# The second normalisation of each expert moved one tick later in a software-pipelined transformer kernel

## Chip, cores and metric

One core of a Trainium2 chip runs the whole program. The time is device microseconds of one execution; a kernel's time is the median of several executions, and the profile shows one execution of its own.

## What is computed

Sixty-four images and texts become sequences of 193 tokens of 128 features (class token, 64 patches, 128 text tokens), pass one attention layer that picks its keys through 64 landmark segments, and then eight experts, each with its own attention and a feed-forward part, gated to two experts per token:

```python
def _expert(x, Wqkv, bqkv, Wo, bo, g1, be1, W1, bf1, W2, bf2, g2, be2):
    ...
    ctx = jnp.einsum('bhqk,bhkd->bhqd', attn, v).transpose(0, 2, 1, 3).reshape(b, s, d)
    ctx = ctx @ Wo.T + bo
    x = _layernorm(x + ctx, g1, be1)
    h = jax.nn.gelu(x @ W1.T + bf1, approximate=False)
    h = jax.nn.gelu(h @ W2.T + bf2, approximate=False)
    return _layernorm(x + h, g2, be2)
h = h + _L0_attn_ref(_layernorm(h, axis=-1), L0_attn_w_qkv, L0_attn_w_proj, L0_attn_b_proj)
h = h + _L0_ffn_ref(_layernorm(h, axis=-1), ...)
```

The change touches the two layer normalisations of an expert, called the first (after its attention) and the second (after its feed-forward part).

## The kernel before

The images go in eight units of eight. Text tokens of one class are alike, so an image has 70 distinct tokens, a unit 560, held as 128 features by 560 tokens in two halves of 280 columns.

For each unit there are eight bodies, zero to seven, one per expert. Body `e` is a software pipeline that is written out by hand for each engine: it does the attention of expert `e`, the first normalisation and the feed-forward part of expert `e-1`, the second normalisation of expert `e-2`, the projections of expert `e+1`, and between them slices of the landmark attention of the next unit (`landmarks(c, e, t)`, t = 0 to 16, the "ticks") or, in bodies six and seven, of the patch embedding (L644) of the unit after that. Each engine runs its own list in the order in which it is written; engines meet at semaphores alone. So the place of a call in the list of an engine is its place in time, and whatever waits holds all that stands behind it on that engine.

The attention of an expert goes image by image, 0 to 7, through three engines. `shifted_scores` (TensorE, L569, four matmuls into `pS`) needs the weights of the image before; `weights` (ScalarE, an exponential from `pS` into `pt`, L1027); `weigh_values` (TensorE, L582, into `pC`) needs these weights and the sums of the image before; `sums` (VectorE, L1396, `pC` into `cxd`).

The first normalisation: `residual1` and `square1` (VectorE, L1407 and L1411), `variance1` (TensorE, L497 into `pB` from `r`), `log_variance` and `inverse_root` (ScalarE, `r<-pB,epsc` and `r<-r`, all ScalarE operations having line L1027), `norm1` (VectorE, L1416), whose result is what `first` (L624, the feed-forward products) reads.

The second: `centre2` (TensorE, L497 into `pA` from `z`), the square (ScalarE, `r<-pA`), `keep_centred2` (VectorE, L1425, `c<-pA`; it waits until the square has read `pA`), `variance2` (TensorE, L497 into `pA` from `r`; it waits for the square and for L1425), `log_variance` (ScalarE, `r<-pA,epsc`), `inverse_root`, and later a scaling on GpSimd (L1267) and `norm2` (L1429). Since `pA` is taken, `first` waits for that logarithm (`after_second_norm`).

In bodies two to five, the "pair bodies", the landmark slices of ticks 3 to 8 finish a pair of images of the next unit. The odd image of the pair goes like this: an exponential at tick 4 (ScalarE, `probs<-probs`), the weighting and its sum at tick 5 (`lm_denominators`, VectorE, L1474, L1476, L1478), a scaling on GpSimd (`norm`, L1249), and at tick 6 TensorE turns the result over (`lm_probs_main`, L700), which waits for GpSimd. The even image's copies are at ticks 3 and 4 (`probs_t<-pL`), its values at tick 5 (L712, then ScalarE `lmcx<-pL`).

Other users of `pA` come at fixed bodies (`large_a0`, `large_a1`); `after_a0` makes `centre2` wait until they have been read: the gate's scores in body seven, the landmark values in body one (`lmv`, L1589), the output rows in body two (`htok`).

Of the kernel before, what the change touches and what calls it, by code (L numbers as in the profile page):

```python
# [82 lines left out]
def build(nc, x_in, xt_in, xr_in, const_in, shared_in, tokw_in, eatt_in, effn_in, outw_in, hidw_in, hidb_in, out):  # L83
    with ExitStack() as ctx:
# [407 lines left out]
        def _(pe):  # L492
# [121 lines left out]
            def variance1(c, f):  # L614
                pe.wait_ge(sq1_ready, c.by(E) + f + 1)
                over_halves(pB, cc("J"), sq1[:, :]).then_inc(var1_done, 1)
# [220 lines left out]
            def has_a1(c, e):  # L837
                return e in (0, 6) and c.unit(1)
# [61 lines left out]
            def body(c, e):  # L900
                att, nxt, ffn, norm2 = c.expert(e), c.expert(e + 1), c.expert(e - 1), c.expert(e - 2)
                if att:
                    shifted_scores(c, e, 0)
                if nxt:
                    project_k(c, e + 1)
                landmarks(c, e, 0)
                if nxt:
                    project_q(c, e + 1)
                if att:
                    shifted_scores(c, e, 1)  # L910
                    weigh_values(c, e, 0)
                landmarks(c, e, 1)
                if ffn:
                    project_out(c, e, e - 1)
                if att:
                    shifted_scores(c, e, 2)
                    weigh_values(c, e, 1)
                large_a0(c, e)
                landmarks(c, e, 2)
                if att:  # L920
                    shifted_scores(c, e, 3)
                    weigh_values(c, e, 2)
                if norm2:
                    after_a0(c, e)
                    centre2(c, e - 2)
                landmarks(c, e, 3)
                if ffn:
                    variance1(c, e - 1)
                if att:
                    shifted_scores(c, e, 4)  # L930
                    weigh_values(c, e, 3)
                landmarks(c, e, 4)
                if norm2:
                    variance2(c, e - 2)
                if att:
                    shifted_scores(c, e, 5)
                    weigh_values(c, e, 4)
                landmarks(c, e, 5)
                if att:
                    shifted_scores(c, e, 6)  # L940
                    weigh_values(c, e, 5)
                if has_a1(c, e):
                    after_second_norm(c, e)
                    large_a1(c, e)
                landmarks(c, e, 6)
                if has_b0(c, e):
                    if ffn:
                        pe.wait_ge(log1_ready, c.by(E) + e)
                    large_b0(c, e)
                if att:  # L950
                    shifted_scores(c, e, 7)
                    weigh_values(c, e, 6)
                landmarks(c, e, 7)
                if ffn:
                    pe.wait_ge(s_effn[(e - 1) % 2], c.by(64) + ((e - 1) // 2 + 1) * 16)
                    pe.wait_ge(x1_ready, c.by(E) + e)
                    if has_a1(c, e):
                        after_a1(c, e)
                    else:
                        after_second_norm(c, e)  # L960
                    first(c, e - 1, 0, 0)
                    first(c, e - 1, 0, 1)
                if att:
                    weigh_values(c, e, 7)
                if nxt:
                    maxima(c, e + 1, 0)
                landmarks(c, e, 8)
                for t in range(9, 15):
                    k, hf = (t - 9) // 2, (t - 9) % 2
                    if nxt:  # L970
                        maxima(c, e + 1, t - 8)
                    if ffn:
                        if t == 9:
                            pe.wait_ge(log1_ready, c.by(E) + e)
                            after_b0(c, e)
                        second(c, e - 1, k, hf)
                        first(c, e - 1, k + 1, hf)
                    if nxt and t == 13:
                        maxima_by_row(c, e + 1, 0)
                    landmarks(c, e, t)  # L980
                if nxt:
                    maxima(c, e + 1, 7)
                if ffn:
                    second(c, e - 1, 3, 0)
                    second(c, e - 1, 3, 1)
                if nxt:
                    maxima_by_row(c, e + 1, 1)
                landmarks(c, e, 15)
                if nxt:
                    project_v(c, e + 1)  # L990
                large_b1(c, e)
                landmarks(c, e, 16)
# [32 lines left out]
        def _(act):  # L1025
# [139 lines left out]
            def body(c, e):  # L1165
                att, nxt, ffn, norm2 = c.expert(e), c.expert(e + 1), c.expert(e - 1), c.expert(e - 2)
                if att:
                    if e == 0:
                        act.wait_ge(lncount_ready, c.u + 1)
                    weights(c, e, 0)  # L1170
                if nxt:
                    high_k(c, e + 1)
                landmarks(c, e, 0)
                if nxt:
                    high_q(c, e + 1)
                if att:
                    weights(c, e, 1)
                landmarks(c, e, 1)
                if att:
                    weights(c, e, 2)  # L1180
                landmarks(c, e, 2)
                if att:
                    weights(c, e, 3)
                if norm2:
                    act.wait_ge(centred2_done, c.by(E) + e - 1)
                    A(halves(sq2[:, :]), pAu, ACT.Square).then_inc(sq2_ready, 1)
                landmarks(c, e, 3)
                if att:
                    weights(c, e, 4)
                landmarks(c, e, 4)  # L1190
                if ffn:
                    log_variance(pBu, ln1, var1_done, log1_ready, c.by(E) + e)
                if att:
                    weights(c, e, 5)
                if ffn:
                    inverse_root(ln1, rs1, log1_ready, rstd1_ready, c.by(E) + e)
                landmarks(c, e, 5)
                if att:
                    weights(c, e, 6)
                if norm2:  # L1200
                    log_variance(pAu, ln2, var2_done, log2_ready, c.by(E) + e - 1)
                landmarks(c, e, 6)
                if att:
                    weights(c, e, 7)
                if norm2:
                    inverse_root(ln2, rs2, log2_ready, rstd2_ready, c.by(E) + e - 1)
                landmarks(c, e, 7)
                if ffn:
                    act.preload_act_table_set(GELU)
                    act.wait_ge(s_effn[(e - 1) % 2], c.by(64) + ((e - 1) // 2 + 1) * 16)  # L1210
                    gelu(c, e - 1, 0, 0)
                    gelu(c, e - 1, 0, 1)
                landmarks(c, e, 8)
                for t in range(9, 15):
                    if ffn:
                        gelu(c, e - 1, (t - 9) // 2 + 1, (t - 9) % 2)
                    landmarks(c, e, t)
                if ffn:
                    act.wait_ge(second_done, c.by(E) + e)
                    A(halves(z[:, :]), pBu, ACT.Gelu, bias=ef(e - 1, "bf2")).then_inc(z_ready, 1)  # L1220
                landmarks(c, e, 15)
                if ffn:
                    act.preload_act_table_set(LN_EXP)
                landmarks(c, e, 16)
                if att:
                    denominators(c, e)
                if e == E - 1 and c.unit(1):
                    act.wait_ge(class_counts_ready, c.u + 2)
                    A(lncount[:, 1, :], lncount[:, 0, :], ACT.Ln).then_inc(lncount_ready, 1)
# [82 lines left out]
        def _(dve):  # L1312
# [322 lines left out]
            def body(c, e):  # L1635
# [17 lines left out]
                if att:  # L1653
                    sums(c, e, 2)
                landmarks(c, e, 2)
                if second:
                    keep_centred2(c, e - 2)
                landmarks(c, e, 3)
                if att:
                    sums(c, e, 3)  # L1660
                landmarks(c, e, 4)
                if att:
                    sums(c, e, 4)
                landmarks(c, e, 5)
                if att:
                    sums(c, e, 5)
                if ffn:
                    norm1(c, e - 1)
                landmarks(c, e, 6)
                if att:  # L1670
                    sums(c, e, 6)
# [96 lines left out]
```

## Time and profile before

| | |
|---|---|
| Median of 3 runs | 2698.62 us (2695.64 to 2708.23) |
| Profiled execution | 2701.39 us, span 2699.3 us |
| TensorE matmul busy | 2308.1 us, 86% of the span |
| VectorE, ScalarE, GpSimd busy | 57%, 52%, 15% |
| One unit in the middle (1336.46 to 1647.11 us) | 310.65 us, TensorE busy 279.19 us, granted clock 0.99 |
| Chain that ended last | TensorE 56%, issue 14%, VectorE 10%, ScalarE 7%, GpSimd 3% |

The page gives TensorE as busy nearly everywhere, so the kernel's time is TensorE's work plus its waits; a change in the order of the work shows itself in the waits. In a timeline a row is one instruction or a few alike in a row: start, duration, engine, line, operation, output and inputs, and in brackets the idle time of the engine ahead of it and what ended it.

### The profile page before, as it was taken

What the parts mean: (1) busy time and instruction counts of PE and PEld (TensorE: products, weight loads), DVE (VectorE), ACT (ScalarE), POOL (GpSimd) and SP (SyncE); (2) the same over time, 40 slices, a digit from 0 to 9 for tenths busy, and PEclk for the clock granted to TensorE, in tenths of its full rate; (3) what the DMA queues carried; (4) which work ended last, traced back from release to release, by engine and by line L of the source; (5) the groups of instructions that cost most, each with busy time, mean ns of one, the idle gap of its engine ahead of it and who ended that gap; (6) DMA issues with size and microseconds to landing.
All of it is one profiled execution on the core that took longest, in us unless ns stands there. A gap on an engine that the chain in (4) does not pass through costs nothing.

```text
span 2699.3 us, 63198 instructions
## 1 busy us (share of the span) xinstructions
PE 2308.1 (86%) x24320; PEld 1754.5 (65%) x24320; DVE 1530.9 (57%) x4076; ACT 1409.3 (52%) x2393; POOL 407.1 (15%) x332
## 2 busy tenths in 40 slices
PE   2756888998889888998889988998889988888986
PEld 2634666676667666676667666676667766666664
DVE  4133566555665566555665556655665656655562
ACT  0021355655565556645565556555655555655664
POOL 0021022101220022001210122101121112200111
PEclk9856899999999999999999999999999999999998
DMA  3201332344234433344334343344333433334432
GB/s 101 82 1 53 107 110 82 121 128 136 84 109 138 124 99 108 112 124 129 105 92 127 112 127 104 106 123 137 93 96 107 136 92 103 96 110 133 137 118 58
DMA packets 189927, 287.49 MB, mean 107 GB/s; under 512 B 30232, under 2 KB 133720, under 8 KB 189256
## 3 DMA queue, kind: packets, MB, share of 16 engines
q1 hardware_dynamic: 189624, 283.33, 34.7%
q8 instruction: 205, 3.36, 0.5%
q14 instruction: 98, 0.80, 0.1%
HBM read 202.78 MB, written 80.44 MB: 105 GB/s over the span
## 4 chain that ended last, share of the span: by engine, by line
PE 56%; issue 14%; DVE 10%; ACT 7%; POOL 3%; DMA 1%; SPq 1%; DVEq 0%; ACTq 0%; POOLq 0%
PE pB L628 8%; PE pA L624 8%; PE pS L547 5%; PE pL L644 5%; PE pB L497 5%; PE pA L497 4%; PE pA L502 4%; PE pC L582 3%; PE pL L673 3%; PE pS L569 2%; DVE routed L1454 2%; PE pL L666 2%; ACT pt L1027 2%; POOL probs L1249 2%; DVE mx L1384 2%
## 5 line engine op out<-in xcount | busy, mean ns | idle before, releaser
L1384 DVE TENSOR_REDUCE mx<-pS 70x4 f32<-70x280 f32 x1024 | 410.0, 440 | 191.2 <-PE pS L547 184.0
L1027 ACT ACTIVATE pt<-pS,lncount 70x560 f32<-70x560 f32 x512 | 368.7, 720 | 209.4 <-PE pS L569 199.8
L1027 ACT ACTIVATE g<-pA,bf1c 128x280 f32<-128x280 f32 x512 | 245.7, 492 | 441.9 <-PE pA L624 441.1
L628 PE MATMUL pB<-g,effn 128*128 128x280 f32 x1024 | 352.4, 436 | 4.8 <-ACT g L1027 2.8
L1396 DVE COPY cxd<-pC 128x140 f32<-128x140 f32 x512 | 153.5, 300 | 314.5 <-PE pC L582 313.4
L624 PE MATMUL pA<-y,effn 128*128 128x280 f32 x1024 | 320.6, 405 | 1.2 <-DVE y L1416 1.0
L547 PEld LDWEIGHTS pS<-ks,qs 127*70 127x70 f16 x4096 | 207.1, 115 | 98.3 <-DVE mx L1384 35.7
L547 PE MATMUL pS<-ks,qs 127*70 127x70 f16 x4096 | 248.0, 202 | 20.7 <-DVE mx L1384 9.3
L569 PE MATMUL pS<-qs,ks 128*70 128x140 f16 x2048 | 215.5, 227 | 41.9 <-ACT pt L1027 32.8
L569 PEld LDWEIGHTS pS<-qs,ks 128*70 128x70 f16 x2048 | 162.1, 112 | 126.3 <-ACT pt L1027 64.5
L582 PE MATMUL pC<-pt,vtok 128*32 128x70 f32 x8192 | 232.2, 231 | 9.0 <-DVE cxd L1396 8.1
L1267 POOL TENSOR_TENSOR r<-r,grow 128x560 f32<-128x560 f32 x64 | 87.8, 1371 | 904.5 <-ACT r L1027 904.5
L624 PEld LDWEIGHTS pA<-y,effn 128*128 128x128 f32 x1024 | 191.8, 191 | 46.5 <-issue 2.1
L582 PEld LDWEIGHTS pC<-pt,vtok 128*32 128x32 f32 x8192 | 145.3, 109 | 80.2 <-issue 38.1
L644 PE MATMUL pL<-patches,tokw 112*128 112x256 f32 x672 | 189.9, 401 | 1.1 <-DVE hA L1435 0.7
L628 PEld LDWEIGHTS pB<-g,effn 128*128 128x128 f32 x1024 | 160.0, 192 | 18.2 <-issue 7.0
L1262 POOL TENSOR_SCALAR chosen<-routed 112x320 bf16<-112x320 f32 x64 | 93.0, 1452 | 437.1 <-DVE routed L1454 437.1
L644 PEld LDWEIGHTS pL<-patches,tokw 112*128 112x128 f32 x672 | 124.5, 197 | 26.1 <-DMA patches<-x_in 1.0
L673 PE MATMUL pL<-klm,qxf 128*128 128x71 f32 x640 | 92.5, 296 | 47.4 <-DVE routed L1454 47.4
L673 PEld LDWEIGHTS pL<-klm,qxf 128*128 128x128 f32 x640 | 84.8, 209 | 61.2 <-DVE routed L1454 61.2
L1249 POOL TENSOR_TENSOR probs<-probs,rden 112x355 f32<-112x355 f32 x64 | 50.6, 790 | 445.3 <-DVE rden L1478 445.3
L1379 DVE COPY vtok<-pA 70x1024 f32<-70x1024 f32 x64 | 78.1, 1221 | 69.6 <-PE pA L502 69.6
(201 smaller groups left out, 3891.9 us busy)
## 6 DMA issues: line engine op xcount, KB each, us to landing
patches<-x_in SPq DMA_DIRECT2D x48, 784.0 KB, 5.9
sumsd<-cxd SPq DMA_DIRECT2D x64, 560.0 KB, 2.9
effn<-effn_in SPq DMA_DIRECT2D x64, 514.0 KB, 3.8
ks<-kd SPq DMA_DIRECT2D x384, 70.0 KB, 2.5
qs<-qd SPq DMA_DIRECT2D x384, 70.0 KB, 2.6
kd<-kh SPq DMA_DIRECT2D x128, 140.0 KB, 2.0
qd<-qh SPq DMA_DIRECT2D x128, 140.0 KB, 1.9
cx<-sumsd SPq DMA_DIRECT2D x64, 280.0 KB
```

The costliest lines, as they stand in the source:

```text
L497: last = mm(psum[:, k, 0:HC], lhsT, halves(rhs)[:, k], start=start, stop=stop)
L502: last = mm(psum[0:NT, b // 4, (b % 4) * D:(b % 4 + 1) * D], x[:, tokens(b)], weight, start=True, stop=True)
L547: last = mm(pS[0:NT, hf, i * NT:(i + 1) * NT], qs[0:SHIFT, e % 2, h, tokens(b)], ks[0:SHIFT, e % 2, h // 2, tokens(b)], start=True, stop=True)
L569: last = mm(o, ks[0:KS, e % 2, p, tokens(b)], qs[0:KS, e % 2, 2 * p:2 * p + 2, tokens(b)], start=True, stop=True)
L582: last = mm(pC[s:s + 32, at:at + NT], vtok[e % 2][:, b * H + h, :], w, start=True, stop=True, tile_position=(0, s))
L624: mm(pA[:, hf, 0:HC], ef(f, "w1", k * D, (k + 1) * D), halves(x1[:, :])[:, hf], start=True, stop=True).then_inc(hidden_done, 1)
L628: last = mm(pB[:, hf, 0:HC], ef(f, "w2", k * D, (k + 1) * D), halves(g[:, k, :])[:, hf], start=(k == 0), stop=(k == FCH - 1), skip_group_c ...
L644: done = mm(pL[:, 0:4 * NP], tokw[:, j, :], patches[:, part % 3, k % PJ, :], start=(j == 0), stop=(j == KJ - 1))
L673: last = mm(pL[:, j * NTP:(j + 1) * NTP], qxf[:, j * RP:j * RP + 128], klm[:, b, 0:NTP], start=True, stop=True)
L1027: return nc.scalar.activation(out_, in_, f, **kw)
L1384: V.tensor_reduce(mx[:, b // 4, 4 * hf:4 * hf + 4, b % 4], pS[0:NT, hf, 0:HC].rearrange("p (h t) -> p h t", h=4), AX, ALU.max)\
L1396: V.tensor_copy(cxd[:, :, tokens(b)], pC[:, 0:2 * NT].rearrange("p (s t) -> p s t", s=2)).then_inc(sums_ready, 1)
```

## The change

The order of the calls in a body changes on three engines; no instruction is added or removed. On TensorE `variance1` now stands behind the values of image two (ahead of tick 3) and `centre2` behind the values of image three (ahead of tick 4), where they stood the other way round, with tick 3 between them; `variance2` moves from behind tick 4 to behind the values of image five (ahead of tick 6). On ScalarE the logarithm and root of the first variance move ahead, to either side of image four's weights, and the square goes behind image five's. On VectorE `norm1` moves from behind the sums of image five to behind those of image three, and `keep_centred2` from ahead of tick 3 to behind the sums of image four, ahead of tick 5.

```diff
@@ TensorE, body
-                if norm2:
-                    after_a0(c, e)
-                    centre2(c, e - 2)
-                landmarks(c, e, 3)
                 if ffn:
                     variance1(c, e - 1)
+                landmarks(c, e, 3)
                 if att:
                     shifted_scores(c, e, 4)
                     weigh_values(c, e, 3)
+                if norm2:
+                    after_a0(c, e)
+                    centre2(c, e - 2)
                 landmarks(c, e, 4)
-                if norm2:
-                    variance2(c, e - 2)
...
                     shifted_scores(c, e, 6)
                     weigh_values(c, e, 5)
+                if norm2:
+                    variance2(c, e - 2)
@@ ScalarE, body
...
-                if norm2:
-                    act.wait_ge(centred2_done, c.by(E) + e - 1)
-                    A(halves(sq2[:, :]), pAu, ACT.Square).then_inc(sq2_ready, 1)
                 landmarks(c, e, 3)
+                if ffn:
+                    log_variance(pBu, ln1, var1_done, log1_ready, c.by(E) + e)
                 if att:
                     weights(c, e, 4)
+                if ffn:
+                    inverse_root(ln1, rs1, log1_ready, rstd1_ready, c.by(E) + e)
                 landmarks(c, e, 4)
-                if ffn:
-                    log_variance(pBu, ln1, var1_done, log1_ready, c.by(E) + e)
                 if att:
                     weights(c, e, 5)
-                if ffn:
-                    inverse_root(ln1, rs1, log1_ready, rstd1_ready, c.by(E) + e)
+                if norm2:
+                    act.wait_ge(centred2_done, c.by(E) + e - 1)
+                    A(halves(sq2[:, :]), pAu, ACT.Square).then_inc(sq2_ready, 1)
                 landmarks(c, e, 5)
@@ VectorE, body
...
                 landmarks(c, e, 2)
-                if second:
-                    keep_centred2(c, e - 2)
                 landmarks(c, e, 3)
                 if att:
                     sums(c, e, 3)
+                if ffn:
+                    norm1(c, e - 1)
                 landmarks(c, e, 4)
                 if att:
                     sums(c, e, 4)
+                if second:
+                    keep_centred2(c, e - 2)
                 landmarks(c, e, 5)
                 if att:
                     sums(c, e, 5)
-                if ffn:
-                    norm1(c, e - 1)
```

VectorE in a pair body, from the landmark scores of tick 2 on, before:

```order
L1467 TENSOR_TENSOR probs<-probs,negmax 112x355
L1425 COPY c<-pA 128x560
L1396 COPY cxd<-pC 128x2x70 x2
L1474 TENSOR_TENSOR probs<-probs,cnt 112x355
L1476 TENSOR_REDUCE den<-probs 112x5
L1478 RECIPROCAL rden<-den 112x5
L1396 COPY cxd<-pC 128x2x70
L1416 SCALAR_TENSOR_TENSOR y<-y,effn,r 128x560
```

and the same place now:

```order
L1467 TENSOR_TENSOR probs<-probs,negmax 112x355
L1396 COPY cxd<-pC 128x2x70
L1416 SCALAR_TENSOR_TENSOR y<-y,effn,r 128x560
L1396 COPY cxd<-pC 128x2x70
L1425 COPY c<-pA 128x560
L1474 TENSOR_TENSOR probs<-probs,cnt 112x355
L1476 TENSOR_REDUCE den<-probs 112x5
L1478 RECIPROCAL rden<-den 112x5
```

L1416 now stands ahead of the landmark denominators (L1474 to L1478), and L1425, which stood three operations ahead of them, is the operation just ahead of them.

ScalarE in a pair body, from the weights of images one to three on (`pt`), before:

```order
L1027 ACTIVATE pt<-pS,lncount 70x560 x3
L1027 ACTIVATE r<-pA 128x560
L1027 ACTIVATE probs_t<-pL 70x448
L1027 ACTIVATE pt<-pS,lncount 70x560
L1027 ACTIVATE probs_t<-pL 70x112
L1027 ACTIVATE probs<-probs 112x355
L1027 ACTIVATE r<-pB,epsc 128x560
L1027 ACTIVATE pt<-pS,lncount 70x560
L1027 ACTIVATE r<-r 128x560
L1027 ACTIVATE lmcx<-pL 128x70
```

and the same place now:

```order
L1027 ACTIVATE pt<-pS,lncount 70x560 x3
L1027 ACTIVATE probs_t<-pL 70x448
L1027 ACTIVATE r<-pB,epsc 128x560
L1027 ACTIVATE pt<-pS,lncount 70x560
L1027 ACTIVATE r<-r 128x560
L1027 ACTIVATE probs_t<-pL 70x112
L1027 ACTIVATE probs<-probs 112x355
L1027 ACTIVATE pt<-pS,lncount 70x560
L1027 ACTIVATE r<-pA 128x560
L1027 ACTIVATE lmcx<-pL 128x70
```

The square (`r<-pA`) went from ahead of image four's weights to behind image five's, with seven operations ahead of it that stood behind it.

TensorE at the same place of a pair body, from the values of image two on:

```order
 L582 MATMUL pC<-pt,vtok 32x70 x8
-L497 MATMUL pA<-z,const 128x280 x2
-L700 MATMUL pL<-const,probs 70x112 x4
-L497 MATMUL pB<-r,const 128x280 x2
-L569 MATMUL pS<-qs,ks 70x140 x4
-L582 MATMUL pC<-pt,vtok 32x70 x8
-L705 MATMUL pL<-const,probs 70x112
-L497 MATMUL pA<-r,const 128x280 x2
```

and what stands there now, up to tick 6:

```order
+L497 MATMUL pB<-r,const 128x280 x2
+L700 MATMUL pL<-const,probs 70x112 x4
+L569 MATMUL pS<-qs,ks 70x140 x4
+L582 MATMUL pC<-pt,vtok 32x70 x8
+L497 MATMUL pA<-z,const 128x280 x2
+L705 MATMUL pL<-const,probs 70x112
+L569 MATMUL pS<-qs,ks 70x140 x4
+L582 MATMUL pC<-pt,vtok 32x70 x8
+L712 MATMUL pL<-probs_t,lmv 32x70 x8
+L569 MATMUL pS<-qs,ks 70x140 x4
+L582 MATMUL pC<-pt,vtok 32x70 x8
+L497 MATMUL pA<-r,const 128x280 x2
```

The first variance (`pB<-r`) comes ahead of tick 3, and the second (`pA<-r`) is now the product just ahead of tick 6.

## Rows read from the trace of the kernel before

**Rows 1.** Waits of TensorE over the span: us in total, times, longest

```profile
PE pL L700 <- POOL probs L1249: 52.2, 36, 2.4
```

**Rows 2.** Chain that ended last, body four: start us, us, what

```profile
1374.90 0.79 POOL probs L1249
```

**Rows 3.** Timeline of TensorE, body four

```profile
1368.24 1.21 PE L497 MATMUL pA<-z,const 128*128 128x280 f32 x4
1369.29 0.55 PE L700 MATMUL pL<-const,probs 112*70 112x112 f32 x4
...
1375.73 0.57 PE L700 MATMUL pL<-const,probs 112*70 112x112 f32 x4 [1.25 <-POOL probs L1249]
```

**Rows 4.** Timeline of VectorE, body four

```profile
1367.63 0.92 DVE L1411 TENSOR_TENSOR r<-y 128x560 f32<-128x560 f32 x1
...
1370.24 0.73 DVE L1425 COPY c<-pA 128x560 f32<-128x560 f32 x1
...
1373.30 0.30 DVE L1396 COPY cxd<-pC 128x140 f32<-128x140 f32 x1 [1.50 <-PE pC L582]
1373.52 0.52 DVE L1474 TENSOR_TENSOR probs<-probs,cnt 112x355 f32<-112x355 f32 x1
```

**Rows 5.** Timeline of ScalarE, body four

```profile
1369.49 0.64 ACT L1027 ACTIVATE r<-pA 128x560 f32<-128x560 f32 x1 [0.86 <-PE pA L497]
...
1371.70 0.25 ACT L1027 ACTIVATE probs_t<-pL 70x112 f32<-70x112 f32 x1
1371.85 0.49 ACT L1027 ACTIVATE probs<-probs 112x355 f32<-112x355 f32 x1
1372.24 0.72 ACT L1027 ACTIVATE r<-pB,epsc 128x560 f32<-128x560 f32 x1
1372.89 0.72 ACT L1027 ACTIVATE pt<-pS,lncount 70x560 f32<-70x560 f32 x1
1373.51 0.66 ACT L1027 ACTIVATE r<-r 128x560 f32<-128x560 f32 x1
1374.07 0.21 ACT L1027 ACTIVATE lmcx<-pL 128x70 f32<-128x70 f32 x1
...
1376.35 0.54 ACT L1027 ACTIVATE probs_t<-pL 70x448 f32<-70x448 f32 x1 [0.83 <-PE pL L700]
1376.79 0.71 ACT L1027 ACTIVATE pt<-pS,lncount 70x560 f32<-70x560 f32 x1
```

**Rows 6.** Timeline of TensorE, bodies six, seven, one and two in turn

```profile
1441.18 1.18 PE L497 MATMUL pA<-z,const 128*128 128x280 f32 x4 [1.12 <-issue]
...
1479.14 1.21 PE L497 MATMUL pA<-z,const 128*128 128x280 f32 x4 [0.77 <-DVE gate L1488]
...
1557.26 1.21 PE L497 MATMUL pA<-z,const 128*128 128x280 f32 x4 [1.55 <-DVE lmv L1589]
...
1597.59 1.21 PE L497 MATMUL pA<-z,const 128*128 128x280 f32 x4 [0.48 <-ACT htok L1027]
...
1605.08 0.57 PE L700 MATMUL pL<-const,probs 112*70 112x112 f32 x4 [1.25 <-POOL probs L1249]
```

**Rows 7.** Timeline of VectorE: the gate in body seven, and L1416 in body six

```profile
1482.20 0.18 DVE L1493 TENSOR_REDUCE gate_s<-gate 112x5 f32<-112x40 f32 x1
...
1484.35 0.29 DVE L1396 COPY cxd<-pC 128x140 f32<-128x140 f32 x1
...
1448.54 0.79 DVE L1416 SCALAR_TENSOR_TENSOR y<-y,effn,r 128x560 f32<-128x560 f32 x1
```

**Rows 8.** Page, costliest groups: busy us, mean ns of one | idle before

```profile
L569 PE MATMUL pS<-qs,ks 128*70 128x140 f16 x2048 | 215.5, 227 | 41.9 <-ACT pt L1027 32.8
L582 PE MATMUL pC<-pt,vtok 128*32 128x70 f32 x8192 | 232.2, 231 | 9.0 <-DVE cxd L1396 8.1
```

**Rows 9.** Windows: length, busy us of each engine, granted clock, DMA share, GB/s

```profile
1508.70:1512.10 3.40, 1.25 (x9) 1.00 (x9) 1.79 (x3) 1.96 (x4) 0.00 (x0) 1.00 0.87 283
1512.15:1515.56 3.41, 3.40 (x26) 1.99 (x24) 1.01 (x3) 1.88 (x4) 0.00 (x0) 0.50 0.06 18
```

More of the change, by code:

```diff
@@ L922, in body @@
                     weigh_values(c, e, 2)
+                if ffn:
+                    variance1(c, e - 1)
+                landmarks(c, e, 3)
+                if att:
+                    shifted_scores(c, e, 4)
+                    weigh_values(c, e, 3)
                 if norm2:
@@ L925, in body @@
                     centre2(c, e - 2)
-                landmarks(c, e, 3)
-                if ffn:
[L928 to L931, printed above, removed]
                 landmarks(c, e, 4)
-                if norm2:
-                    variance2(c, e - 2)
                 if att:
@@ L1183, in body @@
                     weights(c, e, 3)
+                landmarks(c, e, 3)
+                if ffn:
+                    log_variance(pBu, ln1, var1_done, log1_ready, c.by(E) + e)
+                if att:
+                    weights(c, e, 4)
+                if ffn:
+                    inverse_root(ln1, rs1, log1_ready, rstd1_ready, c.by(E) + e)
+                landmarks(c, e, 4)
+                if att:
+                    weights(c, e, 5)
                 if norm2:
@@ L1186, in body @@
                     A(halves(sq2[:, :]), pAu, ACT.Square).then_inc(sq2_ready, 1)
[L1187 to L1190, printed above, removed]
-                if ffn:
-                    log_variance(pBu, ln1, var1_done, log1_ready, c.by(E) + e)
-                if att:
-                    weights(c, e, 5)
-                if ffn:
-                    inverse_root(ln1, rs1, log1_ready, rstd1_ready, c.by(E) + e)
                 landmarks(c, e, 5)
@@ L1660, in body @@
                     sums(c, e, 3)
+                if ffn:
+                    norm1(c, e - 1)
                 landmarks(c, e, 4)
@@ L1666, in body @@
                     sums(c, e, 5)
-                if ffn:
-                    norm1(c, e - 1)
                 landmarks(c, e, 6)
```

## Prediction, made before the changed kernel ran

> **What bounds the kernel now.** The page has TensorE busy for 86% of the span and the other engines for 57% at most, so I read TensorE's waits first: an order can only change how long it stands still. The longest of them in total is L700 waiting for GpSimd's scaling: 52.2 us in 36 waits [rows 1]. In each of the 28 pair bodies of units 0 to 6 that wait is 1.25 us at tick 6 [rows 3, 6], and the scaling before it lies on the chain that ended last [rows 2]. So tick 6 is where a pair body has no slack, and I follow what releases it. In body four GpSimd starts at 1374.90 because VectorE started the denominators (L1474) at 1373.52, and these stood behind the sums of image four, for which VectorE had idled 1.50 us [rows 2, 4]. Their exponential had started at 1371.85 and was long done [rows 5]. From the start of L1474 to that of L700 it is 1375.73 - 1373.52 = 2.21 us.
>
> Outside the pair bodies the waits near the change are others: `centre2` waits 1.12 us in body six, 0.77 in seven, 1.55 in one and 0.48 in two until `pA` is free [rows 6]. The new order puts `variance1`, which writes `pB`, into that time.
>
> **The change, part by part.** All instructions stay, so only waits change.
>
> *Pair bodies.* The denominators now stand behind L1425, L1425 behind the square, and the square behind image five's weights. VectorE cannot overtake, so I add up the way from tick 3 to tick 6, start to start, with steps from the rows of before.
>
> - `variance1` needs the square of `square1`, which ends at 1367.63 + 0.92 = 1368.55 [rows 4]; with 0.05 for the semaphore it starts at 1368.60, where `centre2` started at 1368.24 [rows 3]. L700 of tick 3 follows 1.05 later, as behind `centre2` (1369.29 - 1368.24): 1369.65.
> - ScalarE then has no pause. L700 to its copy 0.62 (1375.73 to 1376.35), copy to the next operation, now the logarithm, 0.44 (1376.35 to 1376.79) [rows 3, 5]. Logarithm to weights of four 0.65, weights to root 0.62, root to the second copy 0.56, copy to exponential 0.15, exponential to weights of five 0.39, each from a neighbouring pair of operations of the same kind [rows 5]. Weights to square 0.62, as weights to root.
> - Square to L1425 0.75 (1369.49 to 1370.24), L1425 to the denominators 0.70, its 0.73 with a small overlap, then 2.21 to L700 [rows 3 to 5].
>
> The sum is 0.62 + 0.44 + 0.65 + 0.62 + 0.56 + 0.15 + 0.39 + 0.62 + 0.75 + 0.70 + 2.21 = 7.71, and tick 6 comes at 1377.36 instead of 1375.73: **1.63 us later**. L1416, also moved ahead of the denominators, is hidden: the root starts at 1369.65 + 0.62 + 0.44 + 0.65 + 0.62 = 1371.98, so L1416 is done by about 1373.5, and L1425 can start only with the square's end, near 1374.4. TensorE cannot use the time, since by then it has only `variance2`, which waits for L1425 too. What follows tick 6 (the copy, image seven's weights, the root, the table load) hangs on it in the same order as before, so the delay stays.
>
> Body two has more slack: `centre2` had waited 0.48 there, `variance1` can start at 1597.11 and L700 of tick 3 at 1598.16, so tick 6 is at 1605.87 instead of 1605.08 [rows 6]: 0.79. For bodies three and five I take body four's figure. A unit loses 3 x 1.63 + 0.79 = 5.68, seven units **39.8 us**.
>
> *The wait ahead of `variance2`.* In the other bodies, too, `variance2` now stands behind the square and L1425. From the start of image five's weights it may start after 0.62 + 0.75 + 0.78 = 2.15 us; TensorE has the scores of six (which wait for those weights, 0.72 and 0.05 for the semaphore [rows 5]) and the values of five to do till then, 215.5/512 + 232.2/512 = 0.87 us at most [rows 8]. That leaves a new wait of 0.5, or more where matmuls overlap: I take 0.6.
>
> - Body six: -1.12 + 0.6 = -0.5, seven times, -3.5.
> - Body one: -1.55 + 0.6 = -0.95, six times, -5.7.
> - Body zero: nothing removed, +0.6, six times, +3.6.
> - Body seven: the 0.77 goes, but L1416 now stands ahead of the gate, and the sums of image four behind it. `variance1` can start at 1479.14 - 0.77 = 1478.37; logarithm, weights and root follow after 1.25, 0.65 and 0.62, so L1416 runs from 1481.6 to 1482.35, the gate takes 2.15 more (1482.20 to 1484.35 before [rows 7]), and the values of image five, due at 1483.6, start at 1484.9. That is 1.2, and 0.2 ahead of `variance2`: +0.6, seven times, +4.2.
> - The eight bodies of the last unit have no landmark work in between: +0.6 each, +4.8.
> - In the tail body after it the first feed-forward product must wait for the whole second chain, square 0.62, L1425 0.75, `variance2` 0.78 and its logarithm 1.25, where L1416 (0.79 [rows 7]) had been last: +2.6.
>
> The sum of these is +6.0; in all 39.8 + 6.0 = **45.8 us**. The profiled execution took 2701.4 us, 2.8 over the median of the runs: 2747.2 by it, 2744.4 by the median. I forecast 2747, 1.8% slower.
>
> **Bounds.** The pair bodies carry the sum. If VectorE meets none of the new waits there and only the length of L1425 (0.70) comes ahead of the denominators, it is 28 x 0.7 = 20 us, and with the other bodies at nothing 2721. If the waits ahead of `variance2` are twice my 0.6 in all 28 other bodies, 17 us come on top: 2764. No DMA moves in the order, and L1416's own price, 0.79 [rows 7], is covered.
>
> **The rivals.**
>
> *The square comes early (faster).* If ScalarE got to the square some 1.6 us sooner than in my sum (by running ahead of TensorE somewhere between tick 3 and image five), L1425 would be done by 1373.5, the denominators would start on time, and only the removed waits would count: 7 x 1.12 + 7 x 0.77 + 6 x 1.55 + 6 x 0.48 = 25.4 us, so 2676. Against it: seven operations are now ahead of the square and ScalarE has no idle time between 1371.70 and 1374.07 to give [rows 5]. Chance 0.06.
>
> *Only L1425's own length counts.* The lower bound above, some 2705 to 2722, if the steps on ScalarE overlap more than their neighbours show. Chance 0.12.
>
> *The clock falls too.* TensorE's granted clock is not always full: after a wait in which it was busy for 1.25 of 3.40 us, the next 3.41 us from 1512.15 on were granted 0.50, its lower level of 1.2 GHz [rows 9]. All 3.41 us of that stretch were filled with work that needs about half the time at 2.4 GHz, so a fall costs some 1.7 us. My sum leaves waits of about 0.6 and 1.0 close together ahead of tick 6. If the clock fell in half of the pair bodies, 14 x 1.7 = 24 us more: 2771; in all, 48 more: 2795. The Trainium skill, "TensorE: Matmul & The Clock Gate", section "HAM oscillation", says that a wait repeated in every step of a loop can put the array back to its half rate each time, so that the price is paid per step; by that rule it would be the 2795. The trace speaks against the full price: no single new wait of my sum is as long as the 2.15 us that TensorE stood idle ahead of that fall. Chance 0.14 for half of the bodies or more.
>
> *A reordering that changes nothing.* If tick 6 slipped by no more than the waits removed, 25.4/28 = 0.9 us per pair body, the time would stay near 2700. The way from tick 3 would have to be 0.7 us shorter than 7.71. Chance 0.06.
>
> **How the numbers follow.** My forecast, 2722 to 2770, has 0.62; clock 0.14; short delay 0.12; no change 0.06; faster 0.06. A measurement of this kernel can tell about 0.5%, 13 us, from no change: slower is 0.62 + 0.14 + most of 0.12 = 0.86, the same 0.08, faster 0.06. The range leaves out the faster case, the unchanged one, the lower part of the short delay and the clock in nearly all bodies: 2716 to 2784.
>
> **What would show it.** In a pair body of the changed kernel: L1425 just ahead of L1474 with its idle time ended by ScalarE's square; L700's wait of tick 6 released by GpSimd and about 1.6 us later against the values of image two; a wait of `variance2` (L497 from `r` into `pA`) on L1425; the 1.12, 0.77, 1.55 and 0.48 gone. I am wrong if L1474 starts right behind the sums of image four in body four, as before, if tick 6 isn't what bounds those bodies, or if the granted clock between 700 and 2300 us falls below the 0.99 of the middle unit.

## The result, and the profile after

The changed kernel took 2744.11 us (median of 4 runs, 2739.46 to 2750.05) against 2701.35 us for the kernel before on the same chip (4 runs, 2695.64 to 2708.23): a ratio of 1.0152, 95% interval 1.0128 to 1.0176. It is slower by some 41 us; 45.8 were forecast. The profiled execution took 2744.02 us, with a span of 2742.0.

TensorE's waits over the span in the changed kernel (us in total, times, longest), to be held against [rows 1]:

```profile
PE pS L569 <- ACT pt L1027: 41.7, 95, 1.8
PE pL L700 <- POOL probs L1249: 39.6, 36, 2.4
...
PE pA L497 <- DVE c L1425: 31.4, 56, 1.6
...
PE pC L582 <- DVE cxd L1396: 17.0, 35, 2.1
```

The total of L700's wait *fell*, from 52.2 to 39.6 us, and still tick 6 is later: a new wait, `variance2` for L1425, now stands ahead of it and takes part of the time. The waits of `centre2` for the gate, `lmv` and `htok` [rows 6] are no longer in the list. Where the time went is seen in body four, engine by engine, with the rows in the order in which they release one another. TensorE up to tick 3, to be read beside [rows 3]:

```profile
1388.00 0.45 PE L582 MATMUL pC<-pt,vtok 128*32 128x70 f32 x16
1388.75 1.21 PE L497 MATMUL pB<-r,const 128*128 128x280 f32 x4 [0.30 <-DVE r L1411]
1389.79 0.55 PE L700 MATMUL pL<-const,probs 112*70 112x112 f32 x4
```

ScalarE from tick 3's copy on, beside [rows 5]:

```profile
1390.38 0.54 ACT L1027 ACTIVATE probs_t<-pL 70x448 f32<-70x448 f32 x1 [1.61 <-PE pL L700]
1390.82 0.71 ACT L1027 ACTIVATE r<-pB,epsc 128x560 f32<-128x560 f32 x1
1391.43 0.72 ACT L1027 ACTIVATE pt<-pS,lncount 70x560 f32<-70x560 f32 x1
1392.04 0.67 ACT L1027 ACTIVATE r<-r 128x560 f32<-128x560 f32 x1
1392.60 0.26 ACT L1027 ACTIVATE probs_t<-pL 70x112 f32<-70x112 f32 x1
1392.74 0.50 ACT L1027 ACTIVATE probs<-probs 112x355 f32<-112x355 f32 x1
1393.13 0.73 ACT L1027 ACTIVATE pt<-pS,lncount 70x560 f32<-70x560 f32 x1
1393.74 0.64 ACT L1027 ACTIVATE r<-pA 128x560 f32<-128x560 f32 x1
```

VectorE, beside [rows 4]:

```profile
1393.53 0.30 DVE L1396 COPY cxd<-pC 128x140 f32<-128x140 f32 x1
1394.42 0.74 DVE L1425 COPY c<-pA 128x560 f32<-128x560 f32 x1 [0.59 <-ACT r L1027]
1395.08 0.52 DVE L1474 TENSOR_TENSOR probs<-probs,cnt 112x355 f32<-112x355 f32 x1
```

And TensorE at tick 6:

```profile
1395.31 1.18 PE L497 MATMUL pA<-r,const 128*128 128x280 f32 x4 [0.57 <-DVE c L1425]
1397.29 0.58 PE L700 MATMUL pL<-const,probs 112*70 112x112 f32 x4 [0.80 <-POOL probs L1249]
```

ScalarE runs from the logarithm to the square without a pause; VectorE has finished the sums of image four, stands idle 0.59 us until the square has read `pA`, and only then copies (L1425) and starts the denominators (L1474). From the values of image two to tick 6 it is 1397.29 - 1388.00 = 9.29 us. In the kernel before these values started here:

```profile
1367.86 0.45 PE L582 MATMUL pC<-pt,vtok 128*32 128x70 f32 x16
```

There it was 1375.73 - 1367.86 = 7.87. Tick 6 is 1.42 us later.

To see the same in all bodies, I measured from one table load for the GELU (ScalarE, once per body, behind tick 6) to the next; such a stretch counts for the body with whose load it ends. The table gives after less before in units 1 to 6, without the bodies in which the granted clock fell (to 0.50, which is 1.2 GHz) in either kernel. Of body one that leaves a single one, in unit 4, of body zero three:

| Body | zero | one | two | three | four | five | six | seven |
|---|---|---|---|---|---|---|---|---|
| forecast | +0.6 | -0.95 | +0.79 | +1.63 | +1.63 | +1.63 | -0.5 | +0.6 |
| measured | +0.53 | -0.88 | +0.61 | +1.40 | +1.42 | +1.22 | -0.58 | +0.68 |

Body seven's part is the one foretold, the values of image five behind the gate's work, and `variance2` behind them:

```profile
1507.05 0.45 PE L582 MATMUL pC<-pt,vtok 128*32 128x70 f32 x16 [1.20 <-DVE cxd L1396]
1507.56 0.30 DVE L1396 COPY cxd<-pC 128x140 f32<-128x140 f32 x1
1507.70 1.18 PE L497 MATMUL pA<-r,const 128*128 128x280 f32 x4 [0.20 <-DVE c L1425]
```

With all bodies, falls of the clock included, the profiled executions differ by 42.7 us, which lie thus: pair bodies +33.5, body six -4.9, seven +3.9, zero +6.3, one -0.6, the last unit's bodies -0.5, the tail body behind it +5.4, the start -0.5.

### The profile page after: what moved, and what is told of

It is laid out like the page before. It is cut to its first block, busy times and chain, and to the rows that moved or that the text cites. A ratio compares the mean times of both kernels' runs of the same rounds, so it can differ in the third digit from the quotient of the medians.

```text
span 2742.0 us, 63198 instructions
## 1 busy us (share of the span) xinstructions
PE 2334.1 (85%) x24320; PEld 1757.0 (64%) x24320; DVE 1517.3 (55%) x4076; ACT 1410.8 (51%) x2393; POOL 406.5 (15%) x332
## 4 chain that ended last, share of the span: by engine, by line
PE 54%; issue 15%; DVE 11%; ACT 7%; POOL 3%; DMA 1%; SPq 1%; DVEq 0%; ACTq 0%; POOLq 0%
PE pB L628 8%; PE pA L624 8%; PE pS L547 5%; PE pB L497 5%; PE pL L644 4%; PE pA L497 4%; PE pA L502 4%; PE pC L582 3%; PE pL L673 3%; DVE routed L1454 2%; PE pL L666 2%; PE pS L569 2%; POOL probs L1249 2%; DVE mx L1384 2%; DVE top L1445 2%
```

## The experiments

Theory A is the prediction's: in the pair bodies L1425, late because of the square, stands ahead of the denominators and sets tick 6; the other bodies pay or win by single waits. Theory B: something else carries the time, above all the clock. The differences "by body" below are those of the table's kind, against the profile of the kernel before shown above. A "low stretch" is one in which the granted clock was 0.50; low stretches are counted in one profiled execution of each kernel.

**The halves of the change.** The second normalisation alone (TensorE; ScalarE and VectorE likewise):

```diff
-                if norm2:
-                    after_a0(c, e)
-                    centre2(c, e - 2)
                 landmarks(c, e, 3)
                 if ffn:
                     variance1(c, e - 1)
...
+                if norm2:
+                    after_a0(c, e)
+                    centre2(c, e - 2)
                 landmarks(c, e, 4)
-                if norm2:
-                    variance2(c, e - 2)
...
                     weigh_values(c, e, 5)
+                if norm2:
+                    variance2(c, e - 2)
```

> The second normalisation alone is a tick later (centre2 behind the values of image three, the square behind image five's weights, L1425 behind the sums of four, variance2 ahead of tick 6); variance1 stays behind tick 3, its logarithm ahead of and its root behind image five's weights, L1416 behind the sums of five. Theory A (the loss is the way square, L1425, denominators, GpSimd, tick 6 of the pair bodies): a pair body is still about 1.4 us longer than before and the time is 2735 to 2752. Theory B (the loss is the first normalisation, put ahead of tick 3 and of the sums of four): the pair bodies are as before and the time is 2690 to 2712.

Measured: 2751.5 us against 2707.05, ratio 1.0162 (1.0146 to 1.0179). Pair bodies three to five are 1.27 to 1.28 us longer where the clock did not fall, body six is 0.59 shorter. The moved second normalisation is enough for the step at tick 6. The total lies in theory A's range, but not by that step alone: in units 2 to 6 the clock fell in each of bodies three to five, which are 1.7 us longer there. A result that was not asked for: body seven is 0.66 *shorter* here, as L1416 stays behind the gate.

The first alone, on ScalarE and VectorE:

```diff
@@ ScalarE
                 landmarks(c, e, 3)
+                if ffn:
+                    log_variance(pBu, ln1, var1_done, log1_ready, c.by(E) + e)
                 if att:
                     weights(c, e, 4)
+                if ffn:
+                    inverse_root(ln1, rs1, log1_ready, rstd1_ready, c.by(E) + e)
                 landmarks(c, e, 4)
-                if ffn:
-                    log_variance(pBu, ln1, var1_done, log1_ready, c.by(E) + e)
                 if att:
                     weights(c, e, 5)
-                if ffn:
-                    inverse_root(ln1, rs1, log1_ready, rstd1_ready, c.by(E) + e)
@@ VectorE
                     sums(c, e, 3)
+                if ffn:
+                    norm1(c, e - 1)
                 landmarks(c, e, 4)
...
                     sums(c, e, 5)
-                if ffn:
-                    norm1(c, e - 1)
```

> Only the first normalisation's operations on ScalarE and VectorE are earlier (logarithm and root to either side of image four's weights, L1416 behind the sums of three); TensorE's order and the second normalisation are as before. Theory A: tick 6 slips by 0.3 to 0.5 us in a pair body, because the sums of four wait a little behind L1416; 2705 to 2720. Theory B: most of the loss is here, 2735 to 2745.

Measured: 2753.48 us, ratio 1.0174 (1.0157 to 1.0191). This lies above the ranges of both theories. Theory A's step is nearly met: pair bodies are 0.25 us longer where the clock kept up, against 0.3 to 0.5 expected. What was missed is what this order does elsewhere. In units 1 to 5 the clock fell in each body seven (+2.9 to +3.1 us) and was low for part of each body six (+1.1 to +1.2), and in units 4 to 6 it fell in body two (+2.4 to +2.5). From unit 1 to the end of the last unit the granted clock was low in 21 stretches, 85 us together; in the kernel before in 7, 27 us, in the changed one in 9, 31 us. For the second alone it was 25 stretches, 92 us. The mean granted clock of all runs says the same: 0.949 to 0.955 for the two halves, 0.959 to 0.961 for the changed kernel. So the halves do not add up to the whole: each half brings falls that the whole does not have.

**The pair bodies alone**: the new order under this condition, else the order of before, on all three engines:

```diff
+                if 2 <= e <= 5 and c.unit(1):
...
+                else:
```

> The new order only in the pair bodies two to five of units 0 to 6, the order of before everywhere else. Theory A: the 28 pair bodies carry nearly the whole difference; each is 1.2 to 1.5 us longer where the clock doesn't fall, body two about half of that: 28 x 1.2 = 34 us, ratio 1.0125 (1.010 to 1.016), and bodies six, seven, zero and one within 0.2 us of before. Theory B (falls of the clock that the bodies around bring about carry it): the pair bodies alone cost under 20 us, ratio below 1.0075.

Measured: 2740.24 us against 2700.39, ratio 1.0132 (1.0099 to 1.0165). Bodies two to five are 0.49, 1.40, 1.41 and 1.22 longer, bodies zero, one, six and seven 0.00 without falls, and the low stretches are as many as in the changed kernel, 9. 7 x (0.49 + 1.40 + 1.41 + 1.22) = 31.6 us, of some 36 measured by the ratio (40 by the medians). This is the cleanest evidence that the pair bodies carry the change's cost.

**Is it L1425 ahead of the denominators?** On VectorE in the changed kernel:

```diff
-                if second:
-                    keep_centred2(c, e - 2)
                 landmarks(c, e, 5)
+                if second:
+                    keep_centred2(c, e - 2)
```

> The changed kernel, but on VectorE L1425 stands behind the landmark denominators (L1474 to L1478) and not ahead of them; TensorE and ScalarE as in the changed kernel. Theory A (in the pair bodies tick 6 is late because L1425, which waits for the square, stands ahead of the denominators): L1474 starts right behind the sums of image four, about 1.3 us earlier against the values of image two, and L700 of tick 6 no longer waits for GpSimd. But variance2, now just ahead of tick 6, still waits for L1425, which comes some 0.3 us later than now; L700 follows 1.05 behind variance2, so that of the 0.8 us for which L700 waits for GpSimd only about 0.6 is won: 28 x 0.6 = 17 us, ratio to the kernel before 1.009 (1.006 to 1.012). Theory B (it is the clock's falls, or the amount of work between ticks, and not this order on VectorE): ratio 1.013 to 1.018 as for the changed kernel. If variance2 were as late as GpSimd, it is 1.015 too, but with variance2 waiting over 1 us for L1425.

Measured: 2747.11 us, ratio 1.0162 (1.013 to 1.0194): no gain, where theory A expected 1.009. It is the last case of the expectation, `variance2` as late as GpSimd. The trace shows why. In body four of unit 4 GpSimd's scaling is done in time and L700 waits for nobody, but `variance2`, ahead of it, waits almost twice as long as in the changed kernel, and there the clock falls:

```profile
1711.40 0.52 DVE L1474 TENSOR_TENSOR probs<-probs,cnt 112x355 f32<-112x355 f32 x1
...
1712.61 0.72 DVE L1425 COPY c<-pA 128x560 f32<-128x560 f32 x1
...
1713.47 2.21 PE L497 MATMUL pA<-r,const 128*128 128x280 f32 x4 [1.09 <-DVE c L1425]
...
1715.47 0.95 PE L700 MATMUL pL<-const,probs 112*70 112x112 f32 x4
```

The stretches before and after the fall (length, busy us of each engine, granted clock, DMA share, GB/s):

```profile
1709.80:1713.20 3.40, 2.06 (x57) 1.40 (x56) 2.67 (x6) 2.97 (x8) 0.43 (x1) 1.00 0.50 121
1713.25:1716.66 3.41, 3.19 (x12) 2.51 (x12) 0.29 (x2) 0.92 (x2) 0.30 (x1) 0.50 0.01 2
```

In the pair bodies without a fall 0.27 us is won against the changed kernel (0.6 in body two), not the 0.6 expected for all; but in bodies three and four of units 2 to 6 the clock fell every time (low for 3.41 us), and such a body is 0.3 to 1.2 us *longer* than in the changed kernel. The wait alone does not decide it: `variance2` waits 1.08 or 1.09 us in all 28 pair bodies of units 0 to 6, and the clock fell in 14 of them, in none of body two and in none of unit 1. So the expectation's order of events was right and its price for the new wait was wrong.

**The square sooner.** In the changed kernel, on ScalarE, the square goes back ahead of tick 4 and of image five's weights:

```diff
+                if norm2:
+                    act.wait_ge(centred2_done, c.by(E) + e - 1)
+                    A(halves(sq2[:, :]), pAu, ACT.Square).then_inc(sq2_ready, 1)
                 landmarks(c, e, 4)
                 if att:
                     weights(c, e, 5)
-                if norm2:
-                    act.wait_ge(centred2_done, c.by(E) + e - 1)
-                    A(halves(sq2[:, :]), pAu, ACT.Square).then_inc(sq2_ready, 1)
```

> The changed kernel, but on ScalarE the square of the second normalisation stands ahead of tick 4's copy and image five's weights, right behind the root of the first. Theory A: the square starts some 1.1 us earlier (at the root's end, about 0.6 behind its start), L1425 then follows the sums of image four instead of the square, 0.6 to 0.7 earlier, and the denominators, GpSimd and tick 6 with it: 28 x 0.65 = 18 us in the pair bodies. Image five's weights come 0.6 later and the scores of six wait that much longer, which costs nothing in pair bodies as long as tick 6 sets their end; in bodies zero, one, six and seven the second variance waits 0.6 less for L1425 and 0.6 more for the values of five, no change. Ratio to the kernel before 1.008 (1.005 to 1.012). Theory B (the square's place does not matter): 1.013 to 1.018.

Measured: 2709.25 us, ratio 1.003 (1.0014 to 1.0046), better than either theory said. Pair bodies three to five are 0.7 us shorter than in the changed kernel, as theory A had it:

```profile
1687.10 0.63 ACT L1027 ACTIVATE r<-pA 128x560 f32<-128x560 f32 x1
...
1688.24 0.73 DVE L1425 COPY c<-pA 128x560 f32<-128x560 f32 x1
...
1688.89 0.52 DVE L1474 TENSOR_TENSOR probs<-probs,cnt 112x355 f32<-112x355 f32 x1
...
1689.68 1.21 PE L497 MATMUL pA<-r,const 128*128 128x280 f32 x4
...
1691.10 0.57 PE L700 MATMUL pL<-const,probs 112*70 112x112 f32 x4 [0.21 <-POOL probs L1249]
```

L1425 follows the sums of image four and L1416 with no idle time, `variance2` does not wait at all, and L700 waits 0.21 instead of 0.80. The miss is in bodies one and six, for which I had expected no change: they, too, are 0.62 and 0.61 shorter. In body six of the changed kernel ScalarE had stood idle 1.35 us just ahead of image five's weights, waiting for their scores; there the square costs nothing and makes nothing late. In body one the 0.66 us for image five's weights stay, but the wait of `variance2` is gone, and the clock fell there in one unit of six instead of five.

**Body seven, and the bodies that win.** Five more kernels follow the single bodies. In the changed kernel, the gate ahead of L1416 on VectorE:

```diff
-                if ffn:
-                    norm1(c, e - 1)
                 landmarks(c, e, 4)
+                if ffn:
+                    norm1(c, e - 1)
```

> As the changed kernel, but on VectorE tick 4 (the gate in body seven, a landmark count in body zero, nothing in the pair bodies) stands ahead of L1416 again. If L1416 ahead of the gate is what costs body seven its 0.67 us: the wait of 1.20 us of the values of image five in body seven goes, bodies seven and zero get 0.5 to 0.7 us shorter, and the time falls by 5 to 9 us, 2735 to 2739. If body seven's loss is the wait ahead of variance2: nothing that can be measured, 2742 to 2746.

Measured: 2731.89 us against 2707.05, ratio 1.0089 (1.0072 to 1.0106). Body seven is 1.13 us shorter than in the changed kernel (-0.45 instead of +0.68), the pair bodies are the same. Body zero stayed at +0.53, by other waits: in unit 6 L735's wait for the count (L1562, which tick 4 holds in body zero) goes from 0.46 to 0.15 us and that of `variance2` from 0.06 to 0.21. The total fell by more than the 5 to 9 us expected: by the ratios it is some 17 us, of which body seven gives 7 x 1.13 = 7.9; where the rest lies is not shown. With this order in bodies one, six and seven alone, in every unit, and the order of before in the others:

> The new order in bodies one, six and seven only (with tick 4 ahead of L1416 on VectorE), the old order in zero and two to five. Theory A: tick 6 as before, body six 0.58 shorter, body seven about as before or 0.7 shorter, body one 0.9 shorter where the clock does not fall: 2684 to 2697. If time saved in one body comes back as a wait in the next: 2697 to 2705.

Measured: 2698.13 us, ratio 0.9967 (0.9955 to 0.998). Bodies one, six and seven are -0.88, -0.58 and -0.45 without falls, bodies zero, four and five 0.00 to 0.01; but in five of units 1 to 6 the clock now fell in bodies two or three, which are 0.9 and 1.1 longer on average. In unit 1, where it did not fall in body two, that body is 0.36 longer all the same, with the order of before: a part of what the body ahead of it wins comes back. Bodies six and seven of units 0 to 6 alone, six in the new order, seven with the second normalisation moved and the first left:

> The new order only where a wait of before goes and none of the new ones is paid: body six as in the changed kernel, body seven with the second normalisation moved and the first one left as it was (L1416 behind the gate), both in units 0 to 6 alone; the order of before everywhere else. Theory A: body six -0.58 and body seven -0.66 as measured in the earlier runs, seven times each: -8.7 us, ratio 0.9968 (0.995 to 0.9985). Theory B (what is won there is lost again by falls of the clock behind it, as in bodies two and three of the run with bodies one, six and seven): ratio 0.9985 to 1.002.

Measured: 2698.95 us against 2700.39, ratio 0.9983 (0.9969 to 0.9998): -0.58 and -0.66 as theory A said, but of the 8.7 us only 4.6 are left by the ratio and 1.4 by the medians, at the edge between the two theories' ranges. In the profiled execution there are falls across bodies two and three of units 2 and 4 (together 1.4 and 2.8 us longer) and one of 6.8 us in body six of the last unit (4.4 longer). The code of those bodies is that of before. Then the whole change with both mends, the square early and the gate first:

> The whole change, with the square ahead of image five's weights (as in e6_square_early) and, in body seven, the gate ahead of L1416 on VectorE (as in e3_gate_first). If both mends add: e6_square_early's 1.003, less 7 x 1.1 us in body seven: ratio 1.000 (0.997 to 1.003), with the pair bodies three to five still 0.5 to 0.7 us longer than before and bodies one, two and six shorter. If body seven gains nothing more once the square is early: 1.003.

Measured: 2702.01 us against 2706.73, ratio 0.9978 (0.9968 to 0.9989). Body seven is -0.45, and the two mends together are a little better than the 1.000 expected; the last unit's body two, with 6.8 us at the low clock in the kernel before and 3.4 with the square alone moved, has none here. And the new order only where it wins (the conditions alone are shown; under each stands one order):

```diff
+                if e in (1, 2, 6) and c.unit(1):
...
+                elif e == 7 and c.unit(1):
...
+                else:
```

> The new order only in bodies where it wins, in units 0 to 6: bodies one, two and six with the square ahead of image five's weights (as in e6_square_early), body seven with the second normalisation moved and L1416 left behind the gate (as in e8_six_seven); bodies zero, three, four, five and the last unit as before. If the differences of single bodies simply add: body one -1.5 six times, two -0.2 six times, six -1.2 seven times, seven -0.66 seven times: -23 us, ratio 0.9915 (0.989 to 0.994). If falls of the clock give it back, as in the earlier runs with some bodies changed, up to 10 us less: 0.994 to 0.998.

Measured: 2676.12 us (4 runs, 2673.61 to 2678.95) against 2706.73, ratio 0.9889 (0.9872 to 0.9905), the fastest of all and at the lower end of what was expected, 0.989 to 0.994. Bodies one, two, six and seven are -1.50, -0.19, -1.19 and -0.66 and the others 0.00, so the single differences do add, to 23 us; the rest of the some 30 is in the last unit, whose body two is 4.6 us shorter, and in fewer falls: low stretches 4 instead of 7 from unit 1 on. The last unit's code is that of before; the kernel before has 6.8 us at the low clock in its body two, this one none. Why it does not fall there now is not shown.

## Why the prediction came true, and where it did not

**The pair bodies: the mechanism as predicted, the size 0.2 us too large.** L1425 stands ahead of L1474 with 0.59 us of idle time that the square ended, `variance2` waits 0.57 for L1425, L700 is released by GpSimd. The way from tick 3 to tick 6 was put at 7.71 us and is 1397.29 - 1389.79 = 7.50; tick 3 itself is 0.36 later, as predicted. Seven of the eleven steps were each 0.01 to 0.07 too long, most of all square to L1425 (0.68 against 0.75), L1425 to the denominators (0.66 against 0.70) and logarithm to weights (0.61 against 0.65). Body five, for which body four's figure was taken, lost only 1.22: there `variance1` waits 0.11 us for L1411, not 0.30. The term of 39.8 us measured 33.5. The experiments bear the cause out from three sides: the pair bodies alone give the loss, the square moved forward takes half of it away (0.7 of 1.4 us in body four; L1425's own length still stands ahead of the denominators), and the denominators moved ahead of L1425 take away L700's wait.

**What that last run adds.** Tick 6 has two things ahead of it, GpSimd's scaling and `variance2`, both hanging on the square. The prediction named only the first as the bound; once it is removed, `variance2` holds nearly as much.

**Waits ahead of `variance2`.** `variance2` waits 0.57 us in body six and 0.20, behind the 1.20, in body seven, and both bodies came out within 0.1 of the forecast. So did body one (-0.95) in the one unit in which the clock kept up. Body zero's number (+0.6) was met as well, but by another wait, and that is luck: `variance2` waits only 0.06 to 0.15 us there in units 1 to 6. What waits is L735 (tick 5), for VectorE's count L1562 of tick 4, ahead of which L1416 now stands as it does ahead of the gate in body seven. Here in unit 6:

```profile
2177.23 0.43 PE L735 MATMUL pL<-ones,onehot 128*70 128x1 bf16 x8 [0.46 <-DVE count L1562]
...
2178.60 1.18 PE L497 MATMUL pA<-r,const 128*128 128x280 f32 x4
```

**Steps that failed.** Body one was to give 5.7 us and gave 0.6. In five of units 1 to 6 the clock fell there, in units 1 and 5 at the new wait of 0.66 us for image five's weights, in the other three around the 0.57 of `variance2`, and the body came out between -0.1 and +0.14 instead of -0.88. Here in unit 5:

```profile
1901.52 0.63 PE L569 MATMUL pS<-qs,ks 128*70 128x140 f16 x4 [0.66 <-ACT pt L1027]
...
1902.91 2.21 PE L497 MATMUL pA<-r,const 128*128 128x280 f32 x4
```

`variance2` takes 2.21 us instead of 1.2; the stretches on both sides of the fall:

```profile
1898.20:1901.60 3.40, 2.74 (x39) 2.42 (x38) 1.11 (x2) 1.80 (x4) 0.00 (x0) 1.00 0.67 156
1901.61:1905.02 3.41, 3.28 (x25) 2.19 (x26) 1.61 (x3) 1.11 (x2) 0.00 (x0) 0.50 1.02 301
```

The last unit was to lose 4.8 us and lost nothing in sum: bodies three to five lost 0.49 each, but body two was 3.25 shorter, as 6.8 us at the low clock in the kernel before are not there after. The tail lost 5.4 instead of 2.6; up to its table load it has 11.2 us at the low clock instead of 3.4. Body zero cost 6.3 instead of 3.6, since in units 3 and 4 it was 2.1 to 2.2 longer; there the clock is low in both kernels and the stall at the loop's entry differs, which I have not taken apart. These errors, with the pair bodies' 6.3 too much, partly cancel: the total is 3 us off, its largest terms up to 6. The sign and most of the size are the mechanism's; that the total came this close is luck.

**The clock rival.** It was given 0.14 and did not happen in the pair bodies of the changed kernel: one of 28 fell, in unit 0, and between 700 and 2300 us the granted clock is 0.99 on average (1.00 in the kernel before). It did come true in a neighbour: with the denominators first, and in each half of the change. The Trainium skill, "TensorE: Matmul & The Clock Gate", section "HAM oscillation", describes a wait in a loop whose price at half rate is paid in every step; it is a wait for transfers, longer than those here. The run with the denominators first agrees in bodies three and four of units 2 to 6 (1.09 us of wait, 3.41 us granted 0.50, every time), but not in body two, where the same wait brought no fall; the changed kernel, with waits of 0.57 and 0.80 at the same place, does not agree.

## What to carry to other kernels

Before an operation that waits is moved forward in an in-order engine's list, look at what stands behind it there and who needs that next: here a copy of 0.7 us that waits for the square held the denominators that set the body's end. Ask also who needs the moved operation itself: letting the denominators pass the copy won nothing, as `variance2`, now just ahead of tick 6, waits for the copy; it helped to bring the square forward. The same order can win in some bodies and lose in others, so cut it by body: the whole change is 1.5% slower, picked bodies with the square one place earlier are 1.1% faster. And the sum of single waits holds only while the clock does; count the low stretches in every run before a difference is put down to the order.

## What was not expected of the hardware

The granted clock fell to 0.50 (1.2 GHz) around waits of 0.66 and 1.09 us, though not at every such wait, with TensorE busy for 2.74 and 2.06 of the 3.40 us before; the prediction had thought of a wait of 2.15 us with 1.25 us busy [rows 9]. A fall of 3.41 us made body one of the changed kernel 0.8 to 1.0 us longer, bodies three and four with the denominators first 0.5 to 1.0 and 1.2 to 1.5, and body four of unit 0 of the changed kernel 1.5; the prediction had taken 1.7. And falls came in bodies whose code and whose neighbours' code was that of before (bodies two and three, with only bodies six and seven changed). What decides whether the clock falls at a given place stays open.
